# A graph network of two layers on one core: the node stage moved into the record stage, six block numbers loaded at once in the sum stage

### Which function is being tuned?

```python
h = x @ W.T
e = leaky_relu(h @ a_left.T [src] + h @ a_right.T [dst], 0.2)
ex = exp(e - segment_max(e, dst)[dst])
alpha = ex / maximum(segment_sum(ex, dst)[dst], 1e-38)
x = layernorm(x + segment_sum(h[src] * alpha, dst))

msg = concatenate([x[dst], edge_attr_32, edge_attr_32_n2], axis=1)
agg = segment_sum(msg, src)
out = 0.5 * (agg @ Wm + bm) + (x @ Wr + br)
x = layernorm(x + out)
```

### Which lines change?

`norm_project_stage` is gone. Its work is done inside `record_stage`, one block of nodes beside one item, spread over seven steps (`LAG`): the first six steps (k from -6 to -1) hold node work alone, the next 51 items are written out, and the hardware loop begins behind them. The root term is computed by a matmul of 256 columns together with the projection, and the bias by a second matmul into the same bank. TensorE waits for `g.parts` of block k before it multiplies item k, so the setup stage now gives each block one item at least. Pool takes over the blanking of the unused feature rows. In the sum stage Vector loads the block numbers of six items behind one another, once in six items, where it loaded one in each item.

```diff
@@ -39,6 +39,9 @@
 
 K = -(-(E // IT + NB - DEPTH) // SLOTS) * SLOTS + DEPTH
 KC = K + 2 * SLOTS
+LAG = 6
+WRITTEN = NB // (2 * SLOTS) * 2
+assert WRITTEN * SLOTS + DEPTH > NB
 TW = D + 3
 SW = D + 2
 RW = D + 1
@@ -85,9 +88,9 @@
 LOOPS = (K - DEPTH) // SLOTS
 
 
-def rounds(eng, n, first, work):
-
-    with eng.Fori(0, n // 2) as pair:
+def rounds(eng, n, first, work, begin=0):
+
+    with eng.Fori(begin // 2, n // 2) as pair:
         i = pair * 2
         for c in range(first, first + 2 * SLOTS):
             work(i, c)
@@ -343,7 +346,7 @@
                 fold(a)
                 dve.wait_ge(s_tot, a + 1)
                 link(nc.vector.tensor_copy(tot[:, a, :], ps[7][:, 0:NBP]))
-                link(nc.vector.tensor_scalar(toti[:, a, :], tot[:, a, :], float(IT - 1), None, ALU.add))
+                link(nc.vector.tensor_scalar(toti[:, a, :], tot[:, a, :], 1.0 if a == DST else 0.0, float(IT - 1), ALU.max, ALU.add))
...
@@ -370,6 +373,7 @@
                     link(nc.vector.tensor_scalar(g.filled[:, :], has[:, :], float(P - 1), None, ALU.add))
                     link(nc.vector.tensor_scalar(g.filled[:, :], g.filled[:, :], P.bit_length() - 1, None, ALU.arith_shift_right))
 
+                    link(nc.vector.tensor_scalar(g.filled[:, 0:SLOTS], g.filled[:, 0:SLOTS], 1, None, ALU.max))
...
@@ -625,139 +629,6 @@
-def norm_project_stage(nc, g):
...
@@ -783,15 +654,37 @@
         apart = sb("apart2", [P, IT], bf16)
         hot_t = sb("hot_t2", [P, 2, IT], bf16)
         to = sb("to", [P, SLOTS, CH], i32)
...
...
+
+        def node(k, far):
+
+            return k + far if isinstance(k, int) and 0 <= k + far < NB else None
+
+        def with_nodes(eng, step):
+            for k in range(-LAG, WRITTEN * SLOTS + DEPTH):
+                step(0, k)
+            rounds(eng, LOOPS, DEPTH, step, WRITTEN)
+            for c in range(DEPTH, 2 * DEPTH):
+                step(LOOPS, c)
 
         @block.sync
         def _(sp):
@@ -830,12 +723,20 @@
                                                 in_=rec[:, s, j, :], in_offset=None,
                                                 bounds_check=E - 1, oob_is_err=False).then_inc(scattered[s], 16)
 
+            nc.gpsimd.memset(feat[FE:P, :, :], 0.0).then_inc(s_blank, 1)
+            pool.wait_ge(s_blank, 1)
+            nc.gpsimd.memset(g.parts[:, NB, :, :], 0.0).then_inc(s_blank, 1)
+            nc.gpsimd.memset(g.sums[:, NB, :], 0.0).then_inc(s_blank, 1)
             ahead(pool, scatter)
 
         @block.scalar
         def _(act):
             def step(i, c):
                 k = i * SLOTS + c
+                n = node(k, 4)
+                if n is not None:
+                    act.wait_ge(s_var, n + 1)
+                    nc.scalar.activation(st[:, 4, n:n + 1], st[:, 3, n:n + 1], ACT.Sqrt).then_inc(s_root, 1)
                 if item(i, c):
 
                     act.wait_ge(edge_in[c % SLOTS], after(i, c, 48))
@@ -850,13 +751,45 @@
                     act.wait_ge(edge_in[(c - 1) % SLOTS], after(i, c - 1, 48))
                     nc.scalar.activation(rec[:, (c - 1) % SLOTS, :, 0:D], ps_g[(c - 1) % 2][:, :].rearrange("p (j n) -> p j n", n=P),
                                          ACT.Copy).then_inc(s_rec, 1)
-
-            skewed(act, step)
+                n = node(k, 5)
+                if n is not None:
+                    act.wait_ge(s_mean, n + 1)
+                    at_least(act, s_sq, n)
+                    nc.scalar.activation(square[:, :], g.x[:, n, :], ACT.Square, bias=st[:, 1, n:n + 1], accum_out=st[:, 2, n:n + 1]).then_inc(s_sq, 1)
+                n = node(k, 1)
+                if n is not None:
+                    act.wait_ge(s_rest, n + 1)
+                    nc.scalar.activation(g.parts[:, n, 1, :], rest[:, n % 2, :], ACT.Copy).then_inc(s_b, 1)
+                n = node(k, 3)
+                if n is not None:
+                    act.wait_ge(s_turned, n + 1)
+                    at_least(act, s_y, n - 1)
+                    nc.scalar.activation(turned[:, n % 2, :], ps_f[n % 2][:, 0:P], ACT.Copy).then_inc(s_cp, 1)
+                n = node(k, 2)
+                if n is not None:
+                    act.wait_ge(s_y, n + 1)
+                    nc.scalar.activation(g.parts[:, n, 0, :], ps_y[n % 2][:, 0:D], ACT.Copy).then_inc(s_a, 1)
+
+            nc.scalar.activation(g.wmr[:, 0:D], g.wmr[:, 0:D], ACT.Copy, scale=0.5).then_inc(s_half, 1)
+            nc.scalar.activation(g.wm2[:, :], g.wm2[:, :], ACT.Copy, scale=0.5).then_inc(s_half, 1)
+            with_nodes(act, step)
 
         @block.tensor
         def _(pe):
             def step(i, c):
                 k = i * SLOTS + c
+                n = node(k, 3)
+                if n is not None:
+                    pe.wait_ge(s_norm, n + 1)
+                    at_least(pe, s_cp, n - 1)
+                    nc.tensor.transpose(ps_f[n % 2][:, 0:P], g.x[:, n, :], g.ident[:, :]).then_inc(s_turned, 1)
+                n = node(k, 2)
+                if n is not None:
+                    pe.wait_ge(s_cp, n + 1)
+                    at_least(pe, s_rest, n - 1)
+                    at_least(pe, s_begun, n - 1)
+                    nc.tensor.matmul(ps_y[n % 2][:, 0:2 * D], turned[:, n % 2, :], g.wmr[:, :], start=True, stop=False)
+                    nc.tensor.matmul(ps_y[n % 2][:, D:2 * D], g.ones[0:1, :], g.brow[:, 2, :], start=False, stop=True).then_inc(s_y, 1)
                 if not item(i, c):
                     return
                 u, s = c % 2, c % SLOTS
@@ -876,6 +809,8 @@
 
                 pe.wait_ge(s_hot_t, k + 1)
                 at_least(pe, s_rec, k - 1)
+                if isinstance(k, int):
+                    pe.wait_ge(s_parts, min(k + 1, NB))
                 for j in range(CH):
                     to_j = ps_g[u][:, j * P:(j + 1) * P]
                     for h in range(PARTS):
@@ -883,8 +818,10 @@
                     mm = nc.tensor.matmul(to_j, feat[:, s, j * P:(j + 1) * P], g.wm2[:, :], start=False, stop=True)
                 mm.then_inc(s_got, 1)
 
-            pe.wait_ge(s_blank, 1)
-            skewed(pe, step)
+            pe.wait_ge(s_half, 2)
+            pe.wait_ge(s_row, 1)
+            pe.wait_ge(s_blank, 2)
+            with_nodes(pe, step)
 
         @block.vector
         def _(dve):
@@ -893,6 +830,19 @@
                 k = i * SLOTS + c
                 u, v, s = c % 2, (c - 1) % 2, c % SLOTS
                 new, old = item(i, c), item(i, c - 1)
+                n = node(k, 0)
+                if n is not None:
+                    dve.wait_ge(s_b, n + 1)
+                    nc.vector.tensor_tensor(g.parts[:, n, 2, :], rest[:, n % 2, :], g.parts[:, n, 1, :], ALU.subtract).then_inc(s_parts, 1)
+                n = node(k, 1)
+                if n is not None:
+                    dve.wait_ge(s_a, n + 1)
+                    at_least(dve, s_parts, n - 1)
+                    nc.vector.tensor_tensor(rest[:, n % 2, :], ps_y[n % 2][:, 0:D], g.parts[:, n, 0, :], ALU.subtract).then_inc(s_rest, 1)
+                n = node(k, 4)
+                if n is not None:
+                    dve.wait_ge(s_sq, n + 1)
+                    nc.vector.tensor_scalar(st[:, 3, n:n + 1], st[:, 2, n:n + 1], 1.0 / D, EPS, ALU.mult, ALU.add).then_inc(s_var, 1)
                 if new:
                     dve.wait_ge(edge_in[s], after(i, c, 48))
                     at_least(dve, s_far, k - 1)
@@ -941,9 +891,30 @@
                     nc.vector.tensor_tensor(to[:, (c - 1) % SLOTS, :], pos[:, v, :], far[:, v, 1, :], ALU.add).then_inc(s_to, 1)
                 if new:
                     nc.vector.tensor_copy(rec[:, s, :, RW - 1], meta[:, s, :, 0]).then_inc(s_src, 1)
-
-            nc.vector.memset(feat[FE:P, :, :], 0.0).then_inc(s_blank, 1)
-            skewed(dve, step)
+                n = node(k, 4)
+                if n is not None:
+                    dve.wait_ge(s_root, n + 1)
+                    nc.vector.reciprocal(st[:, 5, n:n + 1], st[:, 4, n:n + 1]).then_inc(s_rstd, 1)
+                n = node(k, 1)
+                if n is not None:
+                    nc.vector.tensor_tensor(g.sums[:, n, :], g.x[:, n, :], ps_y[n % 2][:, D:2 * D], ALU.add).then_inc(s_begun, 1)
+                n = node(k, 4)
+                if n is not None:
+                    dve.wait_ge(s_rstd, n + 1)
+                    nc.vector.tensor_scalar(g.x[:, n, :], g.x[:, n, :], st[:, 1, n:n + 1], st[:, 5, n:n + 1], ALU.add, ALU.mult).then_inc(s_norm, 1)
+                n = node(k, LAG)
+                if n is not None:
+                    nc.vector.scalar_tensor_tensor(g.x[:, n, :], g.acc[:, n, 0:D], den[:, 1, n:n + 1], g.x[:, n, :], ALU.mult, ALU.add,
+                                                   accum_out=st[:, 0, n:n + 1]).then_inc(s_new, 1)
+                    dve.wait_ge(s_new, n + 1)
+                    nc.vector.tensor_scalar(st[:, 1, n:n + 1], st[:, 0, n:n + 1], -1.0 / D, None, ALU.mult).then_inc(s_mean, 1)
+
```

(37 more changed lines are left out.)

### Where does the old version spend its time?

One profiled execution on the slowest core, in us unless ns is written; L12 is line 12 of the kernel. 1 busy time (PEld: TensorE's weight loads), 2 busy tenths in 40 slices (PEclk: granted clock), 3 DMA queues, 4 the chain that ended last, 5 costly groups with the idle time before them and its releaser, 6 DMA issues. The chain is left out here.

```text
span 5111.0 us, 148573 instructions
## 1 busy us (share of the span) xinstructions
PE 3485.2 (68%) x31371; PEld 3080.3 (60%) x31372; DVE 2837.5 (56%) x14426; ACT 2670.0 (52%) x6600; POOL 3186.5 (62%) x3306
## 2 busy tenths in 40 slices
PE   5667666676667667766666666666666666688886
PEld 4556656665656656655555555656566666576675
DVE  6666666666666666673444444444444444455556
ACT  3556555655555565653333333333333333487787
POOL 3777777777777777517777777777777777300000
PEclk7776667667676776776888787777777777799998
DMA  4222222222222222205555555655556565477675
GB/s 117 55 55 55 55 55 55 55 55 55 55 55 55 55 55 55 40 22 131 133 134 134 135 134 133 134 132 134 133 133 135 132 134 135 127 192 190 191 191 160
DMA packets 766500, 535.58 MB, mean 105 GB/s; under 512 B 553853, under 2 KB 567108, under 8 KB 766144
## 3 DMA queue, kind: packets, MB, share of 16 engines
q1 hardware_dynamic: 661376, 316.99, 30.8%
q0 software_dynamic: 104896, 216.58, 14.9%
HBM read 419.96 MB, written 115.07 MB: 105 GB/s over the span
## 5 line engine op out<-in xcount | busy, mean ns | idle before, releaser
L829 POOL DMA_INDIRECT records<-rec,to x1639 | 1605.8, 980 | 522.7 <-issue 442.6
L447 POOL DMA_INDIRECT rows<-node_table,meta x1639 | 1560.1, 952 | 501.0 <-issue 473.6
L883 PE MATMUL ps_g<-wm,feat 128*128 128x128 f32 x3624 | 1054.5, 383 | 0.0
L844 ACT ACTIVATE apart<-dsts,nid 128x512 bf16<-128x512 int32 x453 | 326.9, 722 | 1255.3 <-DMA feat<-feat_h 1255.2
L530 PE MATMUL ps_o<-rows,wgt 128*128 128x130 f32 x3624 | 779.8, 381 | 75.0 <-DVE wgt L621 70.6
L899 DVE TENSOR_SCALAR rel<-meta,b 128x4 f32<-128x4 int32 x453 | 121.5, 268 | 1231.7 <-DMA feat<-feat_h 1231.6
L882 PE MATMUL ps_g<-first,hot_t 128*128 x5436 | 771.7, 263 | 0.0
L883 PEld LDWEIGHTS ps_g<-wm,feat 128*128 128x128 f32 x3624 | 762.2, 260 | 0.0
L512 PE MATMUL ps_x<-identb,rows 128*128 128x128 bf16 x3624 | 390.9, 273 | 536.8 <-DMA rows<-node_table,meta 515.6
L530 PEld LDWEIGHTS ps_o<-rows,wgt 128*128 128x128 f32 x3624 | 668.6, 275 | 91.2 <-DVE wgt L621 87.2
L512 PEld LDWEIGHTS ps_x<-identb,rows 128*128 128x128 bf16 x3624 | 295.2, 124 | 622.5 <-DMA rows<-node_table,meta 596.8
(11 more groups left out here) (186 smaller groups left out, 5756.8 us busy)
## 6 DMA issues: line engine op xcount, KB each, us to landing
rec<-records SPq DMA_DIRECT2D x453, 258.0 KB, 2.9
dsts<-dst_h SPq DMA_DIRECT2D x453, 256.0 KB
feat<-feat_h SPq DMA_DIRECT2D x453, 128.0 KB
rows<-node_table,meta POOLq DMA_INDIRECT x1639
records<-rec,to POOLq DMA_INDIRECT x1639
meta<-meta_h SPq DMA_DIRECT2D x907, 4.0 KB
node_table<-second SPq DMA_DIRECT2D x1, 3275.0 KB, 20.3
xt_sb<-xt SPq DMA_DIRECT2D x1, 3200.0 KB, 12.7
```

The lines of the kernel that those rows point to most:

```text
L447: pool.indirect_dma_start(out=rows[:, s, j, :], out_offset=None, in_=g.table_d, in_offset=bass.IndirectOffsetOnAxis(ap=meta[:, s, j, 0:1], ...
L829: pool.indirect_dma_start(out=g.rec_d, out_offset=bass.IndirectOffsetOnAxis(ap=to[:, s, j:j + 1], axis=0), in_=rec[:, s, j, :], in_offset= ...
L844: nc.scalar.activation(apart[:, :], dsts[:, c % SLOTS, :], ACT.Abs, bias=g.nid[:, bass.ds(k, 1)], scale=-1.0).then_inc(s_apart, 1)
L883: mm = nc.tensor.matmul(to_j, feat[:, s, j * P:(j + 1) * P], g.wm2[:, :], start=False, stop=True)
```

### How fast was the old version?

| | |
|---|---|
| time, median of 3 runs (lowest to highest) | 5117.33 us (5114.18 to 5117.67) |
| the profiled execution's own time | 5113.0 us |
| its span in the profile | 5111.0 us |
| mean granted TensorE clock | 0.758 |
| busy over the span: TensorE, Vector, Scalar, Pool | 68%, 56%, 52%, 62% |
| the node stage, first to last Vector instruction | 2201.33 to 2278.98 us |

### What did the forecast say?

Pool was taken to bound the record stage and Vector's stream the sum stage; 5117 us less 62 us for hidden node work and 45 us for batched loads gave 5010 us, range 4955 to 5080 us.

### What happened to the run time?

Slower: a run takes 3.4% more time than it did.

| | before | after |
|---|---|---|
| time, median (lowest to highest), 4 runs each | 5115.76 us (5111.38 to 5117.67) | 5286.94 us (5283.92 to 5293.97) |
| span of the profiled execution | 5111.0 us | 5281.9 us |
| first scatter, last scatter issued | 2294.94, 4398.66 us | 2216.28, 4340.74 us |
| first and last `rel` of the sum stage | 4449.6, 5074.6 us | 4391.6, 5245.6 us |

The ratio is 1.0338, with a 95% interval of 1.032 to 1.0356: slower by 171 us. The marks split it. The record stage begins 79 us earlier and ends 58 us earlier; from the first to the last `rel` the sum stage takes 854 us where it took 625 us, 229 us more; 229 - 58 = 171 us.

A forecast was written before the change was run, and what follows sets the result against it.

The forecast's parts named there:

- Pool sets the pace of the record stage and hides the node work: Record stage: Pool takes 5.13 us an item; with single-block node work added, every other engine stays under that pace.
- A gain of 62 us there: Node and record stages: 77.7 us without scatters goes, 15 us for filling the node pipeline comes back; 62 us gained.
- The strongest way to a slower kernel: Record stage: a square root makes Scalar reload its table twice an item, 80 us over 51 items, 5135 us; slower 0.06.
- The sum stage, a gain of 45 us: Sum stage: Vector's stream limits at 1.38 us an item; batching the block-number loads was taken to gain 45 us.
- 80 us: Sum stage, upper case: without the load's 0.48 us gap, TensorE and Scalar limit near 1.2 us an item, over 453 items.
- nothing is gained: Sum stage, lower case: six loads in a row hold Vector as long each as single ones, gain zero.

### Why was the prediction wrong?

The prediction was 5010 us (4955 to 5080 us), 107 us faster; the changed kernel took 5287 us, 171 us slower.

The main cause of the measured outcome is the batch of six block-number loads on Vector. It stops Vector for 4.09 us in every six items, and an item of the sum stage takes 1.92 us instead of 1.38 us. The batch put alone into the kernel before took it from 5117 to 5359 us (one run); the changed kernel with single loads took 5059 us. By stage the change is 58 us gained up to the last scatter and 229 us lost in the sum stage.

- **Pool sets the pace of the record stage and hides the node work: right.** With a block of nodes beside each item Vector worked 3.6 us, Scalar 3.1 us and TensorE 4.1 us in the 5.19 us of an item, and Pool waited for them 5.8 us in 200 us.
- **A gain of 62 us there: 58 us were measured, in part by luck.** Two misses nearly cancel: the first scatter came 17 us earlier than predicted, and the record stage then lost 21 us that the prediction did not have. The prediction took 77.7 us away and put 15 us back for filling the node pipeline. The first scatter came 79 us earlier: from the stage's start the six node steps took 12 us, 2.7 us of them two Vector instructions that ended only with Pool's blanking of the feature rows, and 7 us later came the first scatter, where the start of the record stage had taken 16 us before: the rest of it ran beside the node steps. The stage also began 4 us earlier, which is no more than executions differ by (the first scatter of kernels with the new record stage stood between 2216 and 2221 us). Of the 79 us, 21 us went again in the record stage, where a scatter took 983 ns instead of 972 ns (medians): 0.011 x 1639 = 18 us.
- **The strongest way to a slower kernel, Scalar reloading its table twice an item: did not happen.** The way that did make the kernel slower was not among those named. Over 2198 to 2500 us there is one load of a table, as before the change (us busy, mean ns):

```profile
L739 ACT ACT_TABLE_LOAD x1 | 1.3, 1283 | 0.0
```

- **The sum stage, a gain of 45 us between "80 us" and "nothing is gained": this step failed.** It took the sum stage at 45 us less, between a gain of 80 us if the loads vanish from Vector's stream and none if six in a row hold it as long as six single ones; a loss had no term. Measured was a loss of 229 us. The trace of before has 0.48 us of idle time for a single load, and the prediction read it as the price of a load. It is only the part that shows: a checked load takes 0.70 us on Vector's queue from its start to the next thing that can start (0.30 us the load, 0.19 us the comparison, 0.02 us the assertion, the rest another short register operation and the time between them), and a single one starts together with `rel`, an instruction of 0.22 us that stands ahead of it, so that 0.48 us are left to see. In a batch only the first does. So a batched load shows 4.09 / 6 = 0.68 us, and Vector's stream grows to 1.54 us an item, 0.86 us of work and 0.68 us of load, instead of shrinking.
- **What was not thought of at all: what the others do in the gap.** Vector may lead TensorE by two items, but what was ready kept TensorE busy only for the first 1.2 us of the gap in the turn looked at; TensorE then stood still 3.46 us, and was granted 0.50 of its clock, 1.2 GHz, for the 5.75 us that followed, in which Vector waited for it in its turn. Over 300 us it stood still 3.8 us a gap, and the mean clock of 0.80 gives 4.6 us a turn at the lower level, an estimate. Both were changed by a run of their own: a lead of five items, with the same batch of loads, brought 1.62 us an item and 5164 us; TensorE kept busy with useless matmuls kept its clock at 1.00 and brought 1.64 us and 5172 us. Either ends near Vector's own stream. So of the loss against single loads (5287 - 5059 = 228 us) about half, 115 to 123 us, is the standstill with the clock behind it, and the clock alone is worth 115 us. The other 105 to 113 us stay with the batch: (1.54 - 1.38) x 453 = 72 us of them are Vector's longer stream, and the rest are short waits that no run takes apart.
- **Whether the check behind each load is what keeps the loads in line** was tried: without it six loads still add 0.40 us each to the gap, one after another. Unchecked single loads took 5010 us and an unchecked batch 5071 us. The check costs time, 0.28 us a load, but the batch loses without it too.

The Trainium skill, "TensorE: Matmul & The Clock Gate", section "HAM oscillation — how this bites in real kernels", tells of a TensorE that waits between short bursts of matmuls and starts each burst throttled to half rate; the trace agrees in the main, with a granted clock of 0.50 right behind the standstill of 3.46 us, while the burst behind the next standstill began at the full clock and then fell to 0.50 (0.73 in its first stretch, 0.50 in the one behind), and with 1.00 throughout once the standstill was filled.

The Trainium skill, "Perfetto Trace Analysis", section "Sequencer-only Instruction (DRAIN, etc)", says that of an instruction which only the sequencer works on the profile shows the execution and neither the fetch and decode ahead of it nor what follows; the trace agrees: the three instructions of a load and the short register operation ahead of them last 0.55 to 0.57 us together, and loads follow each other in 0.70 us.

Left open is why a scatter takes 11 ns longer. It did so in every kernel with the new record stage (982 or 983 ns in each), also in its loop, where no node work is left, and not in the kernel that had the old record stage with the new loads (972 ns). No run takes it apart.

### What carries over to other kernels?

The idle time that a queue instruction shows in one place is a lower bound of its price, as part of it may lie under the work ahead of it; moved into a batch it shows all of it (0.48 us here against 0.68 us). The register loads of these runs stood one behind another on Vector, so a batch of them saved nothing and made one long gap of many short ones, and a long gap must be weighed against the work that the next engine has ready (here 1.2 us of a gap of 4.09 us) and against the clock that TensorE loses by standing still. The stage to hide work in is one whose pace a different engine sets: beside Pool's scatters 49 blocks of node work took no time that the trace shows, and the change of that stage gained 58 us, though its scatters became 11 ns longer for a reason that stayed open.

### What did the runs show of the hardware?

- A register load from SBUF on Vector lasts 0.30 us; six with a range check make a gap of 4.09 us, 0.68 us each, and six without one a gap of 2.41 us, 0.40 us each, though nothing between them reads the value.
- Behind a standstill of 3.46 us TensorE was granted 0.50 of its clock for 5.75 us; over 300 us with a standstill in each turn the mean was 0.80; 22 passes of no use in each gap kept it at 1.00 and made the kernel 2.2% faster (5172 against 5287 us).
- Two Vector instructions with little to do ran beside Pool's blanking of 64 x 3072 elements (2197.06 us, 2.65 us) and ended with it; in the kernel before, without it, they took 0.20 and 0.28 us. The changed kernel's timeline of Vector:

```profile
2197.10 2.66 DVE L912 TENSOR_SCALAR den<-first 128x49 f32<-128x49 f32 x1 [0.33 <-PEq L387]
2197.23 2.53 DVE L913 SCALAR_TENSOR_TENSOR brow<-brow 1x128 f32<-1x128 f32 x1
```
